# Cross-attention in an eight-slot pipeline: keys projected an iteration earlier, values in their place, x loaded by batch

### What does this kernel compute?

```python
B, S, D, H, DK = 16, 256, 256, 16, 16
q = heads(layernorm(x) @ Wq.T + bq)          # [B, H, S, DK]
k = heads(ctx @ Wk.T + bk)
v = heads(ctx @ Wv.T + bv)
scores = (einsum('bhqd,bhkd->bhqk', q, k) * tau + delta) / sqrt(DK)
x = x + (softmax(scores) @ v) @ Wo.T + bo
z = layernorm(x)
x = x + experts(z) + shared(z)               # top 2 of 8, capacity 1280; unchanged
```

### What does the change do?

Keys of batch i+2 are projected in slots 1 and 2 of iteration i, evacuated in slot 3, split in slot 4 and copied from slot 4 on, behind the queries of batch i+1 (slot 2). Values of batch i+1 are projected in slot 6 and evacuated in slot 7, with one more buffer for them. The contexts are converted an iteration sooner. x is loaded batch by batch, five ahead, where it was loaded in three pieces at the opening. Loads and fills of constants at the opening are put in another order, and partly on other engines.

```diff
...
 SLOTS = 8
-Q_RING, K_RING, V_RING = 3, 4, 3
+Q_RING, K_RING, V_RING = 3, 4, 4
 K_INCS = 8 * 16
...
 MAX_INCS = 2 * 16
-FIRST = 4
+FIRST = 2
...
-        x_in = [sem("x_in0"), sem("x_in1"), sem("x_in2")]
+        x_in = [sem(f"x_in{n}") for n in range(4)]
         w_in = [sem(f"w_in{n}") for n in range(4)]
...
-            return x_in[0 if b == 0 else 1 if b < FIRST else 2], 16
+            return x_in[b % 4], 16 * (b // 4 + 1)
...
             xv = dram["x"].rearrange("b (c p) d -> p (b c) d", p=P)
-            first = FIRST * TOK_TILES
+            def load_x(b):
+                at = slice(b * TOK_TILES, (b + 1) * TOK_TILES)
+                sp.dma_start(x_res[:, at, :], xv[:, at, :]).then_inc(x_in[b % 4], 16)
...
-            sp.dma_start(x_res[:, 0:TOK_TILES, :], xv[:, 0:TOK_TILES, :]).then_inc(x_in[0], 16)
+            load_x(0)
+            sp.dma_start(delta[:, :], dram["delta"]).then_inc(delta_in, 16)
             load_weight(WK, "WkT")
             load_context(0)
-            sp.dma_start(delta[:, :], dram["delta"]).then_inc(delta_in, 16)
+            load_weight(WQ, "WqT")
             sp.dma_start(ident[:, :], dram["ident"]).then_inc(ident_in, 16)
-            load_weight(WQ, "WqT")
             sp.dma_start(b_qk[:, :, :], dram["b_qk"]).then_inc(bias_in, 16)
             sp.dma_start(tau[:, :], dram["tau"].partition_broadcast(P)).then_inc(bias_in, 16)
+            sp.wait_ge(delta_lo_ready, 1)
+            sp.dma_start(dram["delta_hl"], delta_hl[:, :, :].bitcast(F32)).then_inc(delta_out, 16)
+            load_x(1)
             load_context(1)
-            sp.dma_start(x_res[:, TOK_TILES:first, :], xv[:, TOK_TILES:first, :]).then_inc(x_in[1], 16)
             load_weight(WV, "WvT")
...
             sp.dma_start(bo_row[:, :], dram["bo"].partition_broadcast(P)).then_inc(bo_in, 16)
-            sp.wait_ge(delta_lo_ready, 1)
-            sp.dma_start(dram["delta_hl"], delta_hl[:, :, :].bitcast(F32)).then_inc(delta_out, 16)
-            sp.dma_start(x_res[:, first:NT, :], xv[:, first:NT, :]).then_inc(x_in[2], 16)
             sp.wait_ge(delta_out, 16)
...
             def slot(i, s):
-                if s == 0:
-                    if live(i - 1):
-                        place_maxima(i - 1)
-                    if live(i + 1):
-                        place_keys(i + 1)
+                if s == 0 and live(i - 1):
+                    place_maxima(i - 1)
                 if s == 2 and live(i + 1):
                     place_queries(i + 1)
-                if s == 4 and 2 <= i + 3 < B:
-                    sp.wait_ge(ctx_lo_ready, i + 2)
-                    load_context(i + 3)
+                if s == 4 and live(i + 2):
+                    place_keys(i + 2)
+                if s == 4 and 2 <= i + 4 < B:
+                    sp.wait_ge(ctx_lo_ready, i + 3)
+                    load_context(i + 4)
+                if s == 4 and 2 <= i + 5 < B:
+                    load_x(i + 5)
...
             pool.wait_ge(eps_set, 1)
+            pool.memset(k_st[0][:, :, :].bitcast(F32), 1.0).then_inc(ones_set[0], 1)
             pool.wait_ge(delta_hi_ready, 1)
...
             def slot(i, s):
-                if s == 0 and live(i + 1):
-                    low_keys(i + 1)
+                if s == 0 and live(i + 2):
+                    low_context(i + 2)
                 if s == 2 and live(i + 1):
                     low_queries(i + 1)
-                if s == 3 and live(i + 2):
-                    low_context(i + 2)
+                if s == 4 and live(i + 2):
+                    low_keys(i + 2)
                 if s == 4 and live(i + 3):
...
                 if i == -3 and s == 5:
+                    pool.memset(q_st[0][:, :, :].bitcast(F32), 1.0).then_inc(ones_set[0], 1)
                     pool.wait_ge(bias_in, 2 * 16)
...
                                        tau[:, None, :].to_broadcast([P, DCH, B]), ALU.mult).then_inc(tau_bq_ready, 1)
-                if i == -1 and s in (3, 5):
-                    n = 2 + (s - 3) // 2
-                    pool.memset(k_st[n][:, :, :].bitcast(F32), 1.0).then_inc(ones_set[n], 1)
-                    if n < Q_RING:
-                        pool.memset(q_st[n][:, :, :].bitcast(F32), 1.0).then_inc(ones_set[n], 1)
-                if i == -1 and s in (4, 6):
-                    clear_values((s - 4) // 2)
-                if i == 0 and s == 1:
-                    clear_values(2)
+                if i == -1 and s in (0, 3):
+                    clear_values(s // 3)
+                if i == -1 and s == 6:
+                    pool.memset(k_st[2][:, :, :].bitcast(F32), 1.0).then_inc(ones_set[2], 1)
+                if i == 0 and s in (1, 6):
+                    clear_values(2 + s // 6)
+                if i == 0 and s == 2:
+                    pool.memset(k_st[3][:, :, :].bitcast(F32), 1.0).then_inc(ones_set[3], 1)
...
                     act.wait_ge(v_filled, b - 1)
+                    act.wait_ge(k_filled, b - 1)
                 act.activation(ctx_hi[:, b % 2], ctx_raw[:, b % 2], ACT.Identity).then_inc(ctx_hi_ready, 1)
...
                     high_xnT(i + 2)
-                if s == 3 and live(i - 3):
-                    high_oT(i - 3)
+                if s == 3 and live(i + 2):
+                    take_keys(i + 2)
                 sb_, pair = scores_of(i, s)
...
                     take_queries(i + 1)
-                if s == 2 and live(i + 2):
-                    high_context(i + 2)
-                if s == 3 and live(i):
-                    take_values(i)
+                if s == 2 and live(i - 3):
+                    high_oT(i - 3)
                 if s == 4 and live(i - 2):
...
                     normalise(i + 3)
-                if s == 7 and live(i + 2):
-                    take_keys(i + 2)
+                if s == 7 and live(i + 1):
+                    take_values(i + 1)
+                if s == 7 and live(i + 3):
+                    high_context(i + 3)
                 if i == -2 and s == 5:
...
         def _(dve):
-            for n in range(2):
-                dve.memset(k_st[n][:, :, :].bitcast(F32), 1.0).then_inc(ones_set[n], 1)
-                dve.memset(q_st[n][:, :, :].bitcast(F32), 1.0).then_inc(ones_set[n], 1)
-                if n == 0:
-                    dve.wait_ge(delta_in, 16)
-                    dve.tensor_copy(delta_hl[:, 0], delta[:, :]).then_inc(delta_hi_ready, 1)
+            def ones(stack, n):
+                dve.memset(stack[n][:, :, :].bitcast(F32), 1.0).then_inc(ones_set[n], 1)
...
                     row_maxima(i, s)
-                if s == 0:
-                    if live(i + 1):
-                        high_keys(i + 1)
+                if s == 0 and live(i - 4):
+                    residual_statistics(i - 4, 0)
                 if s == 1 and live(i + 3):
...
                     if live(i - 4):
-                        residual_statistics(i - 4, 0)
+                        residual_statistics(i - 4, 1)
                 if s == 3:
...
                     if live(i + 2):
+                        high_keys(i + 2)
+                    if live(i + 2):
                         low_xnT(i + 2)
-                    if live(i - 4):
-                        residual_statistics(i - 4, 1)
                 if s == 5 and live(i - 3):
...
                         divide(i - 2, 1)
+                if i == -3 and s == 1:
+                    dve.wait_ge(delta_in, 16)
+                    dve.tensor_copy(delta_hl[:, 0], delta[:, :]).then_inc(delta_hi_ready, 1)
                 if i == -3 and s == 4:
...
                     low_weight(WQ)
+                    ones(k_st, 1)
                 if i == -2 and s == 5:
...
                     dve.tensor_copy(bv_cols[:, :, :], bv_col[:, :, None].to_broadcast([P, DCH, P])).then_inc(bv_spread, 1)
+                if i == -1 and s == 4:
+                    ones(q_st, 1)
+                    ones(q_st, 2)
                 if i == -1 and s == 5:
...
-            def project_columns(bank, w, hi, lo):
-                for g in range(DCH):
-                    cols = slice(g * P, (g + 1) * P)
-                    ins = three(bank[:, g], [((w_hi[:, w, c, cols], w_lo[:, w, c, cols]), (hi[:, c], lo[:, c])) for c in range(DCH)])
-                return ins
+            def project_chunk(bank, w, hi, lo, g):
+                cols = slice(g * P, (g + 1) * P)
+                return three(bank[:, g], [((w_hi[:, w, c, cols], w_lo[:, w, c, cols]), (hi[:, c], lo[:, c])) for c in range(DCH)])
...
                 pe.wait_ge(xnT_lo_ready, b + 1)
-                project_columns(bankA[0], WQ, xnT_hi, xnT_lo).then_inc(q_filled, 1)
+                for g in range(DCH):
+                    ins = project_chunk(bankA[0], WQ, xnT_hi, xnT_lo, g)
+                ins.then_inc(q_filled, 1)
...
                     pe.wait_ge(kf_ready, min(b + 2, B))
+                    if live(b - 4):
+                        pe.wait_ge(x_added, b - 3)
                 ins = project_rows(bankA[1], WV, ctx_hi[:, b % 2], ctx_lo[:, b % 2], c)
...
```

(32 more changed lines are left out.)

### Where does the old version spend its time?

One profiled execution on the slowest core, in us unless ns is written; L12 is line 12 of the kernel. 1 busy time (PEld: TensorE's weight loads), 2 busy tenths in 40 slices (PEclk: granted clock), 3 DMA queues, 4 the chain that ended last, 5 costly groups with the idle time before them and its releaser, 6 DMA issues. The chain is left out here.

```text
span 967.8 us, 17101 instructions
## 1 busy us (share of the span) xinstructions
PE 801.3 (83%) x6122; PEld 663.7 (69%) x6122; DVE 633.5 (65%) x1322; ACT 417.9 (43%) x644; POOL 435.8 (45%) x355
## 2 busy tenths in 40 slices
PE   3478999989999886377899999938898898898893
PEld 2356766767666554265788899937787787787783
DVE  5366777777777653767788733216777877867772
ACT  3237676666766553364344444412232222222220
POOL 3632333223332200745344477751746646546545
PEclk9769999999999998788899999977898998998997
DMA  8975678876887500596000023223452362341202
GB/s 262 109 100 92 85 100 101 100 92 88 102 101 97 70 4 1 144 247 148 1 23 22 22 89 127 77 89 111 59 134 79 55 140 61 79 105 36 86 13 23
DMA packets 83975, 84.05 MB, mean 87 GB/s; under 512 B 14701, under 2 KB 80774, under 8 KB 82880
## 3 DMA queue, kind: packets, MB, share of 16 engines
q1 hardware_dynamic: 69312, 73.22, 40.0%
q0 software_dynamic: 14592, 9.88, 6.2%
HBM read 32.63 MB, written 33.88 MB: 69 GB/s over the span
## 5 line engine op out<-in xcount | busy, mean ns | idle before, releaser
L497 DVE TENSOR_REDUCE row_max<-bankM 128x4 f32<-128x1024 f32 x128 | 157.0, 1227 | 95.0 <-PE bankM L611 92.7
L1458 POOL DMA_INDIRECT out_dram<-y_w,tok x80 | 134.5, 1681 | 137.0 <-DVE y_w L1557 89.0
L396 ACT ACTIVATE probs<-bankS 128x1024 f32<-128x1024 f32 x128 | 131.1, 1024 | 98.5 <-PE bankS L624 98.4
L1491 ACT ACTIVATE e_h_f<-e_bank_h,fc_b 128x512 f32<-128x512 f32 (+1 forms) x96 | 59.3, 618 | 203.9 <-PE e_bank_h L1592 162.8
L1279 PE MATMUL acc<-sh_hi,h_parts 128*128 128x256 f32 x512 | 103.0, 285 | 0.0
L611 PE MATMUL bankM<-k_st,q_st 50*128 50x256 f32 x512 | 67.2, 341 | 42.3 <-issue 21.3
L1637 PE MATMUL e_acc<-fc_hi,e_h_hi 128*128 128x256 f32 x320 | 94.5, 295 | 5.9 <-DVE e_h_lo L1571 5.9
L1592 PE MATMUL e_bank_h<-xeT_hi,fc_hi 128*128 128x512 f32 (+1 forms) x192 | 73.5, 383 | 23.1 <-POOL fc_lo L1442 11.6
L1021 ACT ACTIVATE h_parts<-bank_t,sh_b 128x512 fp32r<-128x512 f32 x64 | 44.0, 688 | 111.6 <-PE bank_t L1225 109.9
L1637 PE MATMUL e_acc<-fc_lo,e_h_hi 128*128 128x256 f32 x320 | 91.4, 286 | 0.0
L1637 PE MATMUL e_acc<-fc_hi,e_h_lo 128*128 128x256 f32 x320 | 91.4, 285 | 0.0
(11 more groups left out here) (229 smaller groups left out, 2089.1 us busy)
## 6 DMA issues: line engine op xcount, KB each, us to landing
slots_dram<-zero_row SPq DMA_DIRECT2D x1, 10400.0 KB, 45.5
k_st<-k_hi SPq DMA_DIRECT2D x64, 128.0 KB
q_st<-q_hi SPq DMA_DIRECT2D x64, 128.0 KB, 6.4
scratch<-in_fcT_dram SPq DMA_DIRECT2D x8, 1024.0 KB, 5.1
scratch<-slots_dram SPq DMA_DIRECT2D x8, 520.0 KB, 4.5
xe<-slots_dram SPq DMA_DIRECT2D x8, 520.0 KB, 4.6
ctx_raw<-in_ctxT_dram SPq DMA_DIRECT2D x16, 256.0 KB, 7.1
k_st<-k_lo SPq DMA_DIRECT2D x32, 128.0 KB
```

What stands on the lines that cost most here:

```text
L396: act.activation(probs[:, at:at + 2], bankS[:, :, :, :], ACT.Exp, scale=float(DK) ** -0.5).then_inc(exp_done, 1)
L497: dve.tensor_reduce(row_max[:, :, :, pair].rearrange("r c p -> r p c"), bankM[:, :, :, :], AX_X, ALU.max).then_inc(m_free, 1)
L1458: pool.indirect_dma_start(out=dram["out"].rearrange("b s d -> (b s) d"), out_offset=bass.IndirectOffsetOnAxis(ap=tok[m % 3][:, j:j + 1], a ...
L1491: act.activation(h_f[j % 2][:, 0:cols], bank_h[j % 2][:, 0:cols], ACT.Gelu, bias=b1[m // CH][:, j:j + 1]).then_inc(h_act, 1)
```

### How fast was the old version?

| | before |
|---|---|
| measured time | 961.54 us |
| the profiled execution: own time, span | 969.62 us, 967.8 us |
| TensorE busy, share of the span | 801.3 us, 83% |
| VectorE busy | 633.5 us, 65% |
| ScalarE busy | 417.9 us, 43% |
| GpSimd busy | 435.8 us, 45% |
| first layer-norm statistics, start | 10.71 us |
| first score matmul, start | 36.6 us |
| last row scores, column scores, start | 352.2 us, 372.4 us |
| TensorE busy in 100 to 150 us, 150 to 200 us | 46.52 us, 44.70 us of 50 |
| mean busy share of the DMA engines there | 0.80, 0.74 |
| granted clock there | 1.00, 1.00 |

### Did it help?

The edit saved 3.1% of the run time.

The kernel after took 932.31 us (median of 4 runs, 928.94 to 936.73), the kernel before 962.06 us beside it (4 runs). The ratio is 0.9688 with a 95% interval of 0.9629 to 0.9747. The profiled execution after took 935.43 us, with a span of 933.5 us.

What follows compares the result with a forecast made beforehand. It took TensorE to bound the attention, nearly full except for a 1.80 us transfer wait before each iteration's row scores. 961.5 less 24 (iterations), less 4 (opening), plus 3 (late maxima) gave about 936 us, range 924 to 953 us.

Steps and rivals of the forecast that it cites:

- an iteration would fall from 20.2 to about 18.4 us: Attention loop: with the wait for transfers gone and TensorE's work unchanged, each iteration shortens, 23 to 28 us in all.
- one wait of 1.8 us for 13 iterations: TensorE's idle time between slot 7's last block and the next iteration's first score matmul, 1.80 us, removed each iteration.
- Its upper end, 16 iterations: Top of the attention loop's predicted gain of 23 to 28 us, counted over 13 to 16 iterations.
- the queries' copies would go out 1.5 us sooner and land 3 to 4 us sooner: SyncE's queue: no longer behind 512 KB plus 256 KB of keys, they gain more than the missing 1.80 us.
- the opening 4 us: Kernel start: two pairs of fills leave VectorE ahead of the first statistics, most of x leaves the first burst; 4 us gained.
- 3 us for maxima that would come late: SyncE's queue: the maxima's copies stand behind keys, context and x; occasional waits cost 3 us.
- The strongest other side: Attention loop: 256 KB more x per iteration, maxima 2 us or more late, wait moves to column scores; 965 us, no separate chance.
- two things together: Attention loop: keys' copies go behind the queries' and fall due an iteration later; together they remove the 1.80 us wait.

### Why was the prediction right?

The main cause: before, twelve SBUF-to-SBUF copies of 128 KB, six for the keys and six for the queries of one batch, were all due when that batch's iteration began, in one queue, and the queue finished them 1.3 to 2.2 us after TensorE was ready (1.6 us on average, 17.4 us in 11 waits from 100 to 330 us). The change issues the six for the keys sooner and behind the queries' of the batch before, an iteration ahead of when these keys are used. That wait went to none in the matmul's rows, and the iteration fell from 19.95 to 18.45 us. Two runs show it. With the keys' copies put back ahead of the queries', in the kernel after and with two buffers for their source, the iteration was 20.0 us and the time 956.0 us. With two of the twelve copies left out of the kernel before, and nothing moved, the iteration was 18.55 us and the time 934.9 us.

- The prediction said that an iteration would fall from 20.2 to about 18.4 us, and that this gives 24 us. The mechanism is right, and so is the sum: from first to last row scores it was 315.6 us before and 290.7 us after, 24.9 us less. But its parts differ. It took one wait of 1.8 us for 13 iterations; the 13 even steps gave 1.50 us each, 19.5 us. The other 5.4 us came from the ends of the loop, and the forecast didn't work them out: before, the last wait was 2.6 us long and the granted clock behind it 0.57 from 335 to 343 us, and 1.4 us of value projections moved ahead of the first row scores. So it is partly luck that 24 us came so close. (Its upper end, 16 iterations, would be 28.8 us and not 28.)
- It said that the queries' copies would go out 1.5 us sooner and land 3 to 4 us sooner. Right: they go out 2.2 us sooner, mostly since SyncE no longer issues keys' copies while the queries are ready, and land 2.0 us quicker behind that. The Trainium skill says in DMA: Bandwidth & Descriptors, section "Two DMAs through the same engine are not ordered", that descriptors within one queue of one engine start in order. The trace agrees: the queries' last copies landed 7.5 us after issue behind the keys', and 5.5 us after issue without them ahead.
- It gave the opening 4 us, as fills leave VectorE ahead of the first layer-norm statistics. These start at 3.6 us instead of 10.7 us, and the first row scores 4.3 us sooner. That is two effects: the opening alone, on the kernel before, brought the first row scores from 36.6 to 31.0 us, and the new slots gave 1.3 us of it back. What it is worth in the total is less sure: the opening alone took 959.3 us with an interval of the ratio that reaches 1 (0.9931 to 1.0003), and the kernel after with the old opening took 936.4 us, 4.1 us more than after, with overlapping intervals.
- It took off 3 us for maxima that would come late behind keys, context and x. This term was wrong: no such wait stands among the waits of 100 to 330 us. The one wait for maxima behind that stretch, 0.9 us, is the same in both kernels. The queue works off keys, context and x in time for them. That, and 0.9 us more from the iterations, is most of the way from the forecast 936 us to 932.3 us.
- The strongest other side, that the wait would only move from the row scores to the column scores and the time be 965 us, did not come about: TensorE was busy 49.94 of 50 us from 100 to 150 us, with a DMA share of 0.91.
- It named two things together, the keys behind the queries and due an iteration later. The order alone isn't enough. With the queries put ahead of the keys in the kernel before, both still due at the same point, the time was 1035.7 us. Whether the lead would be enough with the keys still ahead of the queries was not tried.

The split of the keys must sit where its buffer is free. With the copies back in their old place and one buffer, VectorE stood 29.9 us in 10 waits from 100 to 330 us and the kernel took 989.3 us. Left open is a small rest: the kernel after with the copies back and two buffers is 7.75 us faster than before (963.75 less 956.0), of which the opening alone gave 2.7 us. In the profiles its attention ends 4.9 us sooner than before, of which the opening alone gave 2.1 us. What the new slots themselves give was not tried apart.

### What carries over to other kernels?

Before moving transfers, list what is due at one point of the iteration and sum its time in the queue, issuing included: here twelve copies in one stretch of work decided the iteration, though TensorE looked 89 to 93% busy. The cure here was to give part of the transfers more lead, for which rings are deep enough, and to put them behind those that are due first. Their order alone doesn't do it, and moving a copy without its source's buffer makes the producer wait. A cheap test is to leave a few transfers out where they stand: if the wait goes and nothing else moves, the queue was it.

### What did the runs show of the hardware?

The clock can make a wait cost more than its length. Before, with 1.3 to 2.2 us of idle time ahead of the row scores in each 20 us, the granted clock was 1.00 from 100 to 300 us. The one longer wait, 2.6 us at 334.46 us and 0.8 us more soon behind it, was followed by a clock of 0.57 from 335 to 343 us, so mostly the lower of its levels of 1.2 and 2.4 GHz: matmuls of one projection started 0.21 us apart there, and 0.12 us apart from 343 us on. With the queries first and no lead, TensorE stood 4.3 us on average before the row scores, and the clock was 0.86 from 100 to 150 us and 0.90 from 150 to 200 us, between the two levels. 50 us then held 40.7 to 41.2 us of busy time for 390 matmuls, where after has 49.9 us for 529 to 532: 0.105 us each against 0.094 us. So an iteration grew by 4.7 us where 2.5 us were expected: 2.7 us more of wait (4.3 less 1.6), and 2.0 us more of TensorE's own work (20.3 us busy in one iteration, where before has 18.3 us).

The copies within SBUF are slow beside loads. The DMA view of the kernel before, from 163 to 174 us, when the queue holds little but such copies (lines: busy tenths, GB/s, packets), and the row of its first 20 us, whose transfers are nearly all loads from DRAM (the last two numbers are DMA share and GB/s):

```profile
DMA  9999999999899999999999999999999999999999
GB/s 171 108 101 145 134 104 156 138 127 104 86 153 130 115 108 149 134 104 112 149 127 112 112 145 127 108 108 153 119 104 119 156 119 104 134 145 112 101 149 134
DMA packets 1495, 1.38 MB, mean 125 GB/s; under 512 B 163, under 2 KB 1494, under 8 KB 1494
```

```profile
0.00:20.00 20.00, 3.99 (x17) 3.64 (x18) 12.38 (x19) 6.81 (x11) 6.26 (x18) 1.00 0.88 272
```

At a full queue the copies move 125 GB/s, about 1.05 us for each 128 KB, while the loads reach 272 GB/s with the engines 88% busy. These copies go from 128 partitions to 16, in packets under 2 KB; other forms were not run. At 125 GB/s twelve copies are 12.6 us of an iteration of 18.4 us.

The Trainium skill, DMA: Bandwidth & Descriptors, section "Where 436 GB/s comes from", gives 435 GB/s as what binds transfers within SBUF. By that figure twelve copies would be an estimated 3.6 us. This trace disagrees for these copies, and the measurement decides.
